# Attention with its scores two groups ahead, rings of three, and every turn of the loop written out

**Profiler page.** How to read it: one execution, slowest core, us unless ns; L and a number is a source line. 1 busy time by engine, 2 the same in 40 slices (tenths; PEclk the granted TensorE clock), 3 DMA queues, 4 the chain that set the end, 5 groups by cost and what they waited for, 6 DMA issues and landing times.

```text
span 1399.6 us, 24411 instructions
## 1 busy us (share of the span) xinstructions
PE 1245.0 (89%) x6759; PEld 964.0 (69%) x6760; DVE 1094.5 (78%) x2264; ACT 1151.0 (82%) x2029; POOL 321.9 (23%) x307
## 2 busy tenths in 40 slices
PE   2679999999999999999999999999995239999970
PEld 2457777777777777777777777777774228888860
DVE  6658888888889988889889898889887883443438
ACT  5769999999999999999999999999991226666645
POOL 6000000000111111111111121111112455666645
PEclk9989999999999999999999999999997559999995
DMA  4911111122111112211111131111104001111125
GB/s 127 327 50 37 35 37 47 34 64 74 43 35 35 47 43 68 64 40 42 44 34 37 50 98 38 34 37 42 47 23 181 23 8 43 45 47 47 45 60 155
DMA packets 61731, 83.43 MB, mean 60 GB/s; under 512 B 9360, under 2 KB 38160, under 8 KB 61424
## 3 DMA queue, kind: packets, MB, share of 16 engines
q1 hardware_dynamic: 57136, 73.50, 18.2%
q0 software_dynamic: 4544, 9.32, 2.4%
HBM read 61.35 MB, written 20.38 MB: 58 GB/s over the span
## 4 chain that ended last, share of the span: by engine, by line
PE 84%; DVE 8%; SPq 2%; DMA 2%; issue 2%; ACT 1%; POOL 1%; DVEq 0%; ACTq 0%; POOLq 0%
PE ps_acc L653 51%; PE ps_acc L665 8%; PE ps_s L621 8%; PE ps_s L821 7%; PE ps_acc L809 4%; PE ps_acc L802 2%; SPq L372 2%; DVE stats L1011 1%; DVE acc L1021 1%; DVE tile_hot L1286 1%; DVE z_t L1284 1%; DVE acc L1064 1%; PE ps_acc L829 1%; PE ps_acc L694 1%; DMA gu_raw<-back_dram 1%
## 5 line engine op out<-in xcount | busy, mean ns | idle before, releaser
L913 ACT ACTIVATE e_full<-ps_s 128x1024 f32<-128x1024 f32 x512 | 524.1, 1044 | 53.2 <-PE ps_s L621 53.2
L653 PE MATMUL ps_acc<-e_hi,val_hi 128*128 128x512 f32 x1024 | 431.6, 421 | 0.0
L923 ACT ACTIVATE e_hi<-e_full 128x1024 fp32r<-128x1024 f32 (+1 forms) x512 | 410.4, 870 | 0.0
L653 PE MATMUL ps_acc<-e_lo,val_hi 128*128 128x512 f32 x1024 | 404.8, 395 | 0.0
L653 PE MATMUL ps_acc<-e_hi,val_lo 128*128 128x512 f32 x1024 | 401.4, 392 | 0.0
L1159 DVE TENSOR_TENSOR e_lo<-e_full,e_hi 128x1024 fp32r<-128x1024 f32 x256 | 313.0, 1223 | 63.6 <-ACT e_hi L923 61.8
L1162 DVE TENSOR_TENSOR e_lo<-e_full,e_hi 128x1024 fp32r<-128x1024 f32 x256 | 312.0, 1219 | 0.0
L653 PEld LDWEIGHTS ps_acc<-e_hi,val_hi 128*128 128x128 f32 x1024 | 192.7, 188 | 92.4 <-issue 57.3
L653 PEld LDWEIGHTS ps_acc<-e_hi,val_lo 128*128 128x128 f32 x1024 | 193.2, 189 | 45.5
L653 PEld LDWEIGHTS ps_acc<-e_lo,val_hi 128*128 128x128 f32 x1024 | 193.4, 189 | 32.0
L1157 DVE CAST e_hi<-e_full 128x512 fp32r<-128x512 f32 x256 | 107.4, 419 | 78.3 <-ACT e_full L913 61.5
(11 more groups left out here) (181 smaller groups left out, 1325.8 us busy)
## 6 DMA issues: line engine op xcount, KB each, us to landing
stack_l<-xt_dram SPq DMA_DIRECT2D x128, 128.0 KB
stack_r<-xt_dram SPq DMA_DIRECT2D x256, 64.0 KB
xt_dram<-staged SPq DMA_DIRECT2D x12, 512.0 KB, 6.0
w_head<-w_attn SPq DMA_DIRECT2D x64, 64.0 KB, 1.8
gu_raw<-gu_w SPq DMA_DIRECT2D x1, 4096.0 KB, 12.4
val_hi<-xn_dram SPq DMA_DIRECT2D x6, 512.0 KB, 3.8
val_lo<-xn_dram SPq DMA_DIRECT2D x6, 512.0 KB, 4.9
x_sb<-x SPq DMA_DIRECT2D x4, 512.0 KB, 5.8
```

What stands on the lines that cost most here:

```text
L653: last = pe.matmul(ps_acc[j % 2][:, half, :], v[val][:, s, :], e[ring][:, 2 * side + half, :], start=(i == 0 and side == 0 and n == 0), st ...
L913: act.activation(e_full[:, slot % 2, 2 * side:2 * side + 2, :], ps_s[:, 2 * side:2 * side + 2, :], ACT.Exp, scale=SCALE, accum_out=z_sum[j ...
L923: act.activation(e_hi[i % RING][:, units, :], e_full[:, slot % 2, units, :], ACT.Copy).then_inc(hi_act, 1)
```

**Timings so far.**

| what | before |
|---|---|
| time, median of 3 runs | 1403.43 us (1402.62 to 1403.91) |
| the profiled execution | 1401.32 us, span of its profile 1399.6 us |
| TensorE (PE) busy | 1245.0 us, 89% |
| ScalarE (ACT) busy | 1151.0 us, 82% |
| VectorE (DVE) busy | 1094.5 us, 78% |
| GpSimd (POOL) busy | 321.9 us, 23% |
| chain that ended last, by engine | PE 84%, DVE 8% |

**Computes.**

```python
x = layernorm(L0_attn_x)                       # (4, 1024, 128)
y = x.reshape(b, t, 16, 8).transpose(0, 2, 1, 3)
scores = einsum('bhtk,bhsk->bhts', y, y) / sqrt(8)
attn = softmax(scores)
o = einsum('bhts,bsc->bhtc', attn, x)          # values: all 128 channels
x1 = L0_attn_x + layernorm(concat_heads(o) @ weight)
# then: h = x1n + mix(layernorm(x1n)); top-2 of 8 experts; residual, layernorm
```

**Modification.**

`RING` goes from 4 to 3 and `AHEAD` from 3 to 2; the ring's slot is the group's number modulo 3 in place of its place in the head. All 16 turns are written out on TensorE, ScalarE, VectorE and GpSimd; SyncE keeps its loops. The transposes of batch 0, which lay in the last slot of `e_hi`, get a sixth `staged` buffer, and the waits of ScalarE and VectorE for their store go. One wait of VectorE for constants moves to slot 7 by another expression (it was slot 7 before).

```diff
-RING = 4
-AHEAD = 3
+RING = 3
+AHEAD = 2
...
-        staged = [asb(f"staged{i}", [P, 4, HALF], F32R) for i in range(5)]
+        staged = [asb(f"staged{i}", [P, 4, HALF], F32R) for i in range(6)]
...
-        xt_hi = [e_hi[RING - 1][:, 0:2, :], staged[0][:, 0:2, :], staged[2][:, 0:2, :], staged[4][:, 0:2, :]]
-        xt_lo = [e_hi[RING - 1][:, 2:4, :], staged[0][:, 2:4, :], staged[2][:, 2:4, :], staged[4][:, 2:4, :]]
+        xt_hi = [staged[5][:, 0:2, :], staged[0][:, 0:2, :], staged[2][:, 0:2, :], staged[4][:, 0:2, :]]
+        xt_lo = [staged[5][:, 2:4, :], staged[0][:, 2:4, :], staged[2][:, 2:4, :], staged[4][:, 2:4, :]]
...
-        def each_iteration(eng, iteration, end=ITERS):
-            iteration(0, 0)
-            with eng.Fori(1, IPB) as it:
-                iteration(it, 1)
-            for it in range(IPB, ROW_LAST):
-                iteration(it, it)
-            with eng.Fori(ROW_LAST, end) as it:
-                iteration(it, ROW_LAST)
-            for it in range(end, ITERS):
-                iteration(it, it)
+        def each_iteration(iteration):
+            for it in range(ITERS):
+                iteration(it, it)
...
-        def first_parts_stored(eng):
-            eng.wait_ge(first_stored, 16 * PARTS)
-            eng.wait_ge(parts_stored[0], 16 * PARTS)
...
-                ring, val = i % RING, j % 2
+                ring, val = g % RING, j % 2
...
-                    if low == 0 and slot == RING - 1:
-                        first_parts_stored(act)
...
-                        act.activation(e_hi[i % RING][:, units, :], ...
+                        act.activation(e_hi[g % RING][:, units, :], ...
...
-                    full, hi, lo = e_full[:, slot % 2], e_hi[i % RING], e_lo[i % RING]
-                    if low == 0 and slot == RING - 1:
-                        first_parts_stored(dve)
-                    if low == 0 and slot == GROUPS + AHEAD:
+                    full, hi, lo = e_full[:, slot % 2], e_hi[g % RING], e_lo[g % RING]
+                    if low == 0 and slot == 2 * GROUPS - 1:
                         dve.wait_ge(const_ready, CONSTS)
```

More of the change, by code:

```diff
@@ L553, in iteration @@
                         row_root("res", res_step, N_RES * m + 6, res_root, 4 * m + 2)
-            each_iteration(pool, iteration)
+            each_iteration(iteration)
             for i, n in enumerate(TAIL_ROOTS):
@@ L722, in _ @@
                 scores(0, 0, k)
-            each_iteration(pe, iteration, ITERS - 1)
+            each_iteration(iteration)
             for half in range(2):
@@ L922, in iteration @@
                         need(act, exp_done, 2 * g + side + 1)
-                        act.activation(e_hi[i % RING][:, units, :], e_full[:, slot % 2, units, :], ACT.Copy).then_inc(hi_act, 1)
-            each_iteration(act, iteration)
+                        act.activation(e_hi[g % RING][:, units, :], e_full[:, slot % 2, units, :], ACT.Copy).then_inc(hi_act, 1)
+            each_iteration(iteration)
             act.wait_ge(pv_done, GROUPS * NHEAD)
@@ L1169, in iteration @@
                     row_work(it, low, slot)
-            each_iteration(dve, iteration)
+            each_iteration(iteration)
             halves_last = (slice(LAST, MID), slice(MID, NT))
```

**Estimate beforehand.** TensorE was taken to set the attention's time, with the shorter lead making it wait for ScalarE. Waits of 61 and 78 us make 139; 1403 + 139 - 3 gives about 1539 us, range 1505 to 1562 us.

**Outcome.** The edit cost 25.8% of the run time.

The changed kernel takes 1763.03 us (median of 4 runs, 1761.1 to 1771.86) against 1403.03 us in the same session: 1.2578 times the time, interval 1.2541 to 1.2614, which is 360 us more. The profiled execution took 1771.86 us, its span is 1769.8 us.

What follows compares the result with a forecast made beforehand.

Steps and rivals of the forecast that it cites:

- the sum: Over all heads: waits of 61 and 78 us make 139; 1403 + 139 - 3 gives about 1539 us.
- TensorE was full in the attention: In the attention loop: TensorE busy 59.91 of 60 us, so writing the turns out gives almost nothing back.
- 42 waits of 1.85 us, 78 us: At the projection: TensorE waits about 1.85 us per head for ScalarE's evacuation, 78 us over 42 heads.
- 5.23 less 3.34: From group 2's scores: ScalarE needs 5.23 us through the evacuation; TensorE is at the projection after 3.34.
- 21 waits of 2.9 us, 61 us: Heads 0 and 2 of turns with row work: `weighted` of group 0 waits for ScalarE's row steps, 61 us.
- The 3 us that the forecast took off for an earlier start: At the attention's start: the pipeline fills a group earlier, giving some 3 us back.

**Why the prediction was right about two waits and wrong about the sum.**

The forecast was 1539 us, 136 us slower; measured were 1763 us, 360 us slower. The direction held, the size did not.

Right: that TensorE was full in the attention, so that writing the turns out gives nothing. The kernel before with only that change took 1403.83 us against 1404.31.

Right: that with the lead cut from three groups to two the evacuation comes behind a group's exponentials and copies, and TensorE waits for it at the projection. Forecast: 42 waits of 1.85 us, 78 us (the forecast's own terms, 5.23 less 3.34, give 1.89). Measured: 42 waits, 80.2 us. Putting the evacuation one group earlier, with the add already moved, took all but one of the waits away and 82 us with them.

Right: that `weighted` of group 0 (TensorE's multiplication of the exponentials with the values) waits for ScalarE's row steps. Forecast: 21 waits of 2.9 us, 61 us. Measured: 21 waits, 64.0 us. The 3 us that the forecast took off for an earlier start cannot be told apart in these runs.

Wrong: the step "the sum", which took these two for all that the shorter lead delays. It left out a third wait of the same kind: TensorE's row steps in heads 1 and 3 of a turn first ask that the head before be added, and VectorE adds its second half only behind the split of a group whose scores now come a group later. That is 32 waits of 3.2 us, 103.1 us. The wait stood in the code, in both heads of every turn, with or without rows to work on. With VectorE adding that half one group earlier, behind group 3 of the next head, the kernel took 1608 us, 155 us less.

Wrong: the same sum priced a wait at its length. Behind waits of 3 us TensorE's granted clock is 0.50 to 0.57 for some microseconds, and its matmuls start 0.43 us apart in place of 0.23. This is most of the 113 us left over when the 247 us of waits are taken from 360. It is shown by doing more: with 735 matmuls put into the waits for the evacuation and the add, work and waits even, the kernel took 1703 us in place of 1763. The share of each wait, counted in the trace of the changed kernel: 53 us behind the add (the run with the earlier add gave 155 less 103, 52 us), 57 us behind the row steps (TensorE is busy 51 us longer than before when nearly only these are left), and 19 us behind the evacuation, where 10 of the 42 waits were followed by the lower clock. The Trainium skill, page "TensorE: Matmul & The Clock Gate", section "HAM oscillation — how this bites in real kernels", tells of the same pattern: a kernel whose TensorE waits for DMA between bursts of matmuls starts the next burst at the lower clock. The trace agrees for waits on other engines, with 0.50 from 508 to 512 us.

Not weighed at all: the ring. With the lead back at three and the ring of three kept, the kernel took 1437 us, 33 us more than before; its trace shows ScalarE waiting 84 times, 55.6 us, for a slot, and a head of 15.83 us in place of 15.42. At the lead of two this hardly shows: the lead alone, with the ring of four, took 1753.5 us in one run, 10 us under the whole change.

The main cause, then, is the lead of the scores: alone it brings 350 of the 360 us, in one run, and with the lead put back 326 of the 360 us go. Of the 360, 247 us are waits, and most of the rest is slow clock, for the greater part behind the waits of about 3 us. Whether the last 10 us belong to the ring or to the scatter of a single run is open. So is why ten of the waits of 1.8 to 2.0 us for the evacuation were followed by slow matmuls (as at 302 us) and 32 were not.

**What to carry to other kernels.**

A lead in a software pipeline does not only hide one producer: every step of another engine that is placed by the same group number moves with it. When it is cut, go through all waits of the engine that is full and ask for each behind which group its releaser stands, not only for the waits that the data path names. And price a wait of TensorE of several microseconds above its length when the matmuls behind it run at the lower clock.

**What the runs showed of the hardware.**

More work made the kernel faster: 735 matmuls of 0.23 us, 168 us of work, put where TensorE waited for 169 us, took 60 us off the time, since the clock no longer fell there. The lower level showed as 0.50 in windows that followed waits of about 3 us; it followed 52 of the 53 waits for the add and the row steps, and 10 of the 42 waits of about 1.9 us for the evacuation. Taking these shorter waits away returned 82 us for 81 us of waiting: 22 us of slow clock behind them went, but the slow clock behind the waits that stayed grew by 16 us. So a price per wait cannot be read from one run that removes it, as the clock behind the other waits moves too.
